# Softmax sums of the last attention units moved to the start of the next unit, and the first weight splits of the feed-forward stage reordered

## The diff under test

In the last three units (29, 30, 31) and behind them, the sums leave `SM` and become a part of their own, `SU`, with a claimed bank of their own; in a unit it stands right behind the first part of `ST`. `SM` is left out of unit 31. The two padding claims at the end fall away. In `plan`, the first weight split (`W`, chunk 0) moves from ahead of unit 31 to behind its last `ST` part, the second (chunk 1) from ahead of `T` to behind it, the third (chunk 2) from ahead of the first `M1` to behind the second; the sums of unit 31 stand ahead of the first `M1`, not behind it.

```diff
-    PAD = 2
+    PAD = 0
...
         out += [("ST", u, 0)] + s_part(0)
+        out += [("SU", u, 0)] * (u > DIRECT)
...
-        out += [("SM", u, 0)] + s_part(3)
+        out += [("SM", u, 0)] * (u <= DIRECT or u + 1 < UNITS) + s_part(3)
...
-    END = [("AV", UNITS - 1, 0), ("PAD", 0, 0), ("SM", UNITS, 0), ("N", UNITS - 1, 0),
+    END = [("AV", UNITS - 1, 0), ("PAD", 0, 0), ("SU", UNITS, 0), ("N", UNITS - 1, 0),
...
-                    freed.append([(mrow_ready, u + 2)] * (u + 1 < UNITS) + [(recip_done, u)] * (u > 0))
+                    freed.append([(mrow_ready, u + 2)] * (u + 1 < UNITS) + [(recip_done, u)] * (0 < u <= DIRECT))
+                elif kind == "SU":
+                    freed.append([(recip_done, u)])
...
-            if kind == "SM":
+            if kind in ("SM", "SU"):
                 bank = claim(n)
                 if 0 < u <= DIRECT:
                     pe.wait_ge(added, POOL_HEADS * u)
-                for kt in () if u <= 0 else ((0,) if u <= DIRECT else range(KT)):
+                sums = u > 0 and kind == ("SM" if u <= DIRECT else "SU")
+                for kt in () if not sums else ((0,) if u <= DIRECT else range(KT)):
...
-            if kind == "SM" and u > 0:
+            if kind == ("SM" if u <= DIRECT else "SU") and u > 0:
                 dve.wait_ge(sums_done, u)
                 dve.reciprocal(rsum[:, :], sums_bank(u - 1)).then_inc(recip_done, 1)
...
     unit(30, ("N", 0, 1), ("WL", 0, 1))
-    m(("ROOT", 0, 0), ("W", 0, 0))
-    out.append((first, first_parts[32]))
+    m(("ROOT", 0, 0))
+    at = [s[:3] for s in first_parts[32]].index(("ST", 31, 3)) + 1
+    out.append((first, first_parts[32][:at]))
+    m(("W", 0, 0))
+    out.append((first, first_parts[32][at:]))
+    m(*[("T", 0, x) for x in range(4)])
     m(("W", 0, 1), ("WL", 0, 2))
-    m(*[("T", 0, x) for x in range(4)])
-    out.append((first, first_parts[33][:1]))
-    m(("W", 0, 2), ("M1", 0, 0))
-    out.append((first, first_parts[33][1:5]))
-    m(*[("M1", 0, x) for x in (1, 2, 3)])
+    out.append((first, first_parts[33][:3]))
+    m(("M1", 0, 0))
+    out.append((first, first_parts[33][3:5]))
+    m(("M1", 0, 1), ("W", 0, 2), ("M1", 0, 2), ("M1", 0, 3))
     m(("WL", 0, 3))
     out.append((first, first_parts[33][5:]))
```

More of the change, by code:

```diff
@@ L172, in step @@
         return out
-    USES = {"S": QT, "Q": 1, "K": 1, "SM": 1, "V": 1, "OUT": 1, "PAD": PAD}
-    END = [("AV", UNITS - 1, 0), ("PAD", 0, 0), ("SM", UNITS, 0), ("N", UNITS - 1, 0),
+    USES = {"S": QT, "Q": 1, "K": 1, "SM": 1, "SU": 1, "V": 1, "OUT": 1, "PAD": PAD}
+    END = [("AV", UNITS - 1, 0), ("PAD", 0, 0), ("SU", UNITS, 0), ("N", UNITS - 1, 0),
            ("NL", UNITS - 1, 0), ("OUT", B - 1, 0), ("OUT", B - 1, 1)]
@@ L200, in attention0 @@
     assert ALL_USES % len(GEN) == 0
-    counts = [k for part in parts for kind, u, x, k in part if kind in ("SM", "PAD") for k in range(k, k + USES[kind])]
+    counts = [k for part in parts for kind, u, x, k in part if kind in ("SM", "SU", "PAD") for k in range(k, k + USES[kind])]
     def filled(n):
@@ L224, in sums_bank @@
     def sums_bank(u):
-        return psum[:, GEN[use_of["SM", u + 1, 0] % len(GEN)], LAT:2 * LAT]
+        use = use_of["SM" if u < DIRECT else "SU", u + 1, 0]
+        return psum[:, GEN[use % len(GEN)], LAT:2 * LAT]
     def staged(m):
@@ L281, in tensor @@
                                        stop=(u <= DIRECT or kt == KT - 1), skip_group_check=True)
-                if u > 0:
+                if sums:
                     mm.then_inc(sums_done, 1)
-                if u + 1 < UNITS:
+                if kind == "SM" and u + 1 < UNITS:
                     for sem, value in freed[use_of["S", u + 1, HPG - 1] + QT - 1]:
```

## The program it belongs to

```python
h = jnp.concatenate([x, latents], axis=1)
q = (latents @ q_w + q_b).reshape(b, k_len, NH, DH)
kv = (h @ kv_w + kv_b).reshape(b, p + k_len, NH, DH, 2)
attn = jnp.einsum('bkhd,bnhd->bhkn', q, kmat) / DH
attn = softmax(where(full_mask, attn, -inf))
attn_out = jnp.einsum('bhkn,bnhd->bkhd', attn, v).reshape(b, k_len, H)
attn_out = attn_out @ out_w + out_b + residual
out = rmsnorm(attn_out, postnorm_w)
out = jax.nn.gelu(out @ mlp_w1 + mlp_b1) @ mlp_w2 + mlp_b2
x = out + residual
...
x = second_cross_attention(x, ctx_2048)        # its result is returned
```

## Baseline

| | |
|---|---|
| median of 3 runs | 1430.01 us (1429.15 to 1433.03) |
| the profiled execution's own time | 1430.61 us |
| its span | 1428.4 us |
| PE busy | 93% of the span |
| DVE, ACT, POOL busy | 56%, 47%, 46% |
| mean granted clock | 0.974 |
| first `ST` matmul of unit 31 | at 551.56 us |
| exponentials of unit 31 (ScalarE) | 555.59 to 559.65 us |
| `T` of the feed-forward stage (PE) | 561.95 to 563.92 us |
| `AV` of unit 31 (PE) | 564.46 to 566.39 us |
| low part of the weights, second chunk (GpSimd) | 565.88 to 570.57 us |
| first `M2` matmul | at 591.46 us |

### One profiled run, no edit

One profiled execution on the slowest core, in us unless ns is written; L12 is line 12 of the kernel. 1 busy time (PEld: TensorE's weight loads), 2 busy tenths in 40 slices (PEclk: granted clock), 3 DMA queues, 4 the chain that ended last, 5 costly groups with the idle time before them and its releaser, 6 DMA issues.

```text
span 1428.4 us, 20468 instructions
## 1 busy us (share of the span) xinstructions
PE 1334.3 (93%) x7822; PEld 882.0 (62%) x7822; DVE 794.9 (56%) x981; ACT 671.3 (47%) x1213; POOL 654.0 (46%) x665
## 2 busy tenths in 40 slices
PE   4789999999999996999999999999999999999987
PEld 4566767777777764778888888764444344443433
DVE  5456666656676667242132321257777776767772
ACT  3234443444444345243223322227676766766664
POOL 3157565666657543251101004421856656646543
PEclk9989999999999999999999999999999999999999
DMA  5325343444434344321102013424447545564341
GB/s 190 102 63 135 87 125 91 107 108 111 125 83 126 88 120 133 133 89 38 51 1 89 1 37 112 63 53 80 107 90 141 109 85 135 98 128 91 63 106 61
DMA packets 71041, 134.00 MB, mean 94 GB/s; under 512 B 17672, under 2 KB 23168, under 8 KB 70944
## 3 DMA queue, kind: packets, MB, share of 16 engines
q1 hardware_dynamic: 62880, 123.15, 35.3%
q0 software_dynamic: 7776, 8.95, 2.3%
q10 hardware_dynamic: 288, 0.59, 0.2%
HBM read 56.11 MB, written 13.17 MB: 49 GB/s over the span
## 4 chain that ended last, share of the span: by engine, by line
PE 58%; DVE 14%; SPq 10%; DMA 8%; ACT 3%; issue 3%; POOL 3%; DVEq 0%; ACTq 0%; POOLq 0%
PE ps L25 13%; PE ps L26 12%; PE ps L27 12%; SPq L213 8%; PE ps L1124 7%; PE ps L1135 6%; DVE a_rsum L408 3%; DMA a_QKS<-a_srcC 3%; DVE a_mx L398 3%; DVE a_hT_lo L387 2%; PE ps L301 2%; PE ps L1105 1%; DMA a_QKS<-a_mrow 1%; ACT a_PT L1208 1%; DMA sums_rows<-a_O 1%
## 5 line engine op out<-in xcount | busy, mean ns | idle before, releaser
L1247 DVE TENSOR_REDUCE a_mx<-ps 128x2 f32<-128x1024 f32 x243 | 293.7, 1221 | 88.5 <-PE ps L1105 88.5
L1208 ACT ACTIVATE a_PT<-ps 128x512 f32<-128x512 f32 x512 | 272.7, 595 | 114.5 <-PE ps L1124 114.0
L1124 PE MATMUL ps<-a_QKS 49*128 49x512 f32 x512 | 199.7, 465 | 20.1 <-DMA a_QKS<-a_mrow 8.9
L398 DVE TENSOR_REDUCE a_mx<-ps 128x1 f32<-128x512 f32 x256 | 162.4, 683 | 95.5 <-PE ps L271 95.3
L1124 PEld LDWEIGHTS ps<-a_QKS 49*128 49x128 f32 x512 | 83.1, 190 | 182.5 <-ACT a_PT L1208 120.5
L1105 PE MATMUL ps<-a_QKS 48*128 48x512 f32 x486 | 189.1, 467 | 3.3 <-DVE a_mx L1247 2.8
L740 DVE TENSOR_TENSOR m_g_lo<-m_g,m_g_hi 128x512 fp32r<-128x512 f32 x64 | 47.4, 741 | 256.8 <-ACT m_g_hi L691 256.4
L359 ACT ACTIVATE a_PT<-ps 128x512 f32<-128x512 f32 x256 | 133.1, 610 | 71.7 <-PE ps L301 71.7
L458 POOL TENSOR_TENSOR a_PT<-a_PT 128x512 f32<-128x512 f32 x112 | 147.7, 1319 | 16.1 <-PE ps L315 16.1
L684 ACT ACTIVATE m_g<-ps,m_b_col 128x512 f32<-128x512 f32 x64 | 44.1, 689 | 234.1 <-PE ps L27 233.9
L1135 PE MATMUL ps<-a_PT,a_V 128*32 128x512 f32 x1024 | 141.1, 624 | 0.2 <-ACT a_PT L1208 0.2
(11 more groups left out here) (149 smaller groups left out, 2564.3 us busy)
## 6 DMA issues: line engine op xcount, KB each, us to landing
a_QKS<-a_srcM SPq DMA_DIRECT2D x128, 128.0 KB, 4.8
a_QKS<-a_srcA SPq DMA_DIRECT2D x126, 96.0 KB, 2.1
a_QKS<-a_srcB SPq DMA_DIRECT2D x126, 96.0 KB, 2.1
a_QKS<-a_srcC SPq DMA_DIRECT2D x126, 96.0 KB, 2.1
a_V<-hT SPq DMA_DIRECT2D x32, 256.0 KB, 3.8
m_stage<-w SPq DMA_DIRECT2D x16, 512.0 KB, 4.8
a_QKS<-a_srcA SPq DMA_DIRECT2D x64, 128.0 KB, 4.4
a_recips<-recips_rows POOLq DMA_DIRECT2D x30, 256.0 KB, 3.7
```

The costliest lines, as they stand in the source:

```text
L398: dve.tensor_reduce(mx[:, q, x:x + 1], psum[:, GEN[(n + q) % len(GEN)], :], AX_X, ALU.max).then_inc(gen_released, 1)
L1124: pe.matmul(psum[:, bank, :], QKS[rows, slot, pair, L + kt * P:L + (kt + 1) * P], QKS[rows, slot, pair, 0:L], start=True, stop=True).then_ ...
L1208: act.activation(PT[:, kt, 2 * a + pair, :], psum[:, c.piece % ST_BANKS, :], ACT.Exp, scale=SCALE).then_inc(ring_done, 1)
L1247: dve.tensor_reduce(mx[:, v % 2, q, pair:pair + 3:2], psum[:, bank:bank + 2, :], AX_X, ALU.max).then_inc(gen_released, 1)
```

## A guess before measuring

It took TensorE's waits at the border, not TensorE itself, as the limit there: -6.7, -2.1 and -1.5 against a 1.9 us wait gave -8.4, less 1.4 for clock and lost overlap: -7, so 1423 us, range 1418.5 to 1427.5.

## Timing with the edit

New time over old: 0.9931, so faster.

| | before | after |
|---|---|---|
| median us, 10 runs each | 1430.85 (1421.83 to 1438.37) | 1421.53 (1411.43 to 1426.97) |
| ratio to before, 95% interval | | 0.9931 (0.9903 to 0.9959) |
| profiled execution, us | 1430.61 | 1411.43 |
| its span, us | 1428.4 | 1409.3 |
| mean granted clock in it | 0.974 | 0.985 |

The account below looks back on a forecast made before the run.

Parts of the forecast that it names:

- the cause was the one named: At the border TensorE waits 3.70 us in unit 31 for exponentials and 3.81 us before the first M1 for transposed rows.
- The four normalizing operations on VectorE take 7.93 us beside GpSimd's splits: At the border before the change, VectorE's four normalizing operations take 7.93 us beside GpSimd's splits.
- unit 31 would start as before: Earlier sums in units 29 and 30 save little, as transposed maxima wait for delayed maxima; unit 31 starts near 551.5.
- Exponentials start near 552.3, pause for the sums and end near 557.7: In unit 31 on ScalarE, with the split gone, exponentials start near 552.3, pause for the sums, end near 557.7.
- the first M1 would start 6.7 us earlier: At the border on TensorE, the first M1 starts near 563.5 instead of 570.21, -6.7 us.
- the sums between the first two M1 leave (-2.1): On TensorE, the sums no longer stand between the first two M1, -2.1 us.
- M1 runs at full clock (-1.5): The first M1 took 4.3 us at a lowered clock where later ones take 2.7, -1.5 us.
- the third M1 waits (1.9): GpSimd, with the residual's 2.86 us ahead, ends split 1 near 570.8, so the third M1 waits about 1.9 us.
- the sum of -8.4: Total of the border's predicted savings and the third M1's wait, -8.4 us, before the deduction.
- The 1.4 us taken off for clock and lost overlap: Deduction of 1.4 us from the predicted saving of 8.4 us, for clock and lost overlap.
- the forecast of -7: Whole kernel: 7 us less, 1423 us, with a chance of 0.84 for faster by over 0.3%.
- TensorE is nearly full from M2 on: From M2 on TensorE is nearly full, so what the border saves should reach the end.

## Afterwards

### Why the prediction was right, and which sizes were off

The change made the kernel faster by 9.3 us in the medians (ratio 0.9931, 0.9903 to 0.9959), and the cause was the one named: at the border between the attention and the feed-forward stage TensorE waited for a chain over ScalarE, VectorE and GpSimd, and the change shortened that chain. Before, TensorE waited 3.70 us for the exponentials of unit 31 and 3.81 us ahead of the first M1; after, 0.97 and 0.75, with a new wait of 1.06 us ahead of the third M1. Counted from the square root on ScalarE to the first M2, 39.28 us became 30.90. Of these 8.38 us, 5.3 are waits and 3.1 are matmuls that no longer ran at the lowered clock.

Most of it lies in the new order of the feed-forward steps: alone it gave 32.05 us, 7.2 of the 8.4, while the early sums alone gave 37.18. By the traces no single move carries it. The first weight split moved alone gave 37.12 us, so 5.07 us of the new order belong to the other moves: the second and third split behind T and the second M1, and the last sums ahead of the first M1. Of these only the last sums were put back by themselves, which cost 1.06 us behind the first M1; the second and third split were not run by themselves, and their share is open. Before, the second split's two ScalarE operations of 1.04 us stood ahead of T's high parts. Timed, the first split moved alone reached 0.9942 (0.9922 to 0.9962), more than the 2.2 us of its trace explain and not to be told from the whole change; that difference stays open.

Put back into the changed kernel, the first split cost 3.46 us; 2.47 of them came back when only GpSimd's half was held until the rows were normalized. These are single executions, and part of both numbers is TensorE's clock: its waits changed by 1.9 us in each case.

"The four normalizing operations on VectorE take 7.93 us beside GpSimd's splits": right, and the runs show it as cause and not as neighbourhood. They took 7.92 us in each of the two runs where GpSimd subtracted at once, and 1.67 or 1.68 us wherever it didn't, with the same code. The Trainium skill, page "SBUF — State Buffer", section "SBUF: two separate sides", says that GpSimd and a VectorE operation of a two-port mode take one shared pair of ports in turn, each for a whole instruction, and that the loser blocks. By that rule, the trace agrees: single ones of these four last up to 2.59 us beside GpSimd operations of 2.35 to 2.55 us, and 0.48 us else.

That unit 31 would start as before, since the earlier sums only delay the maxima: wrong, by 1.3 us. From the start of unit 30 to that of unit 31 it took 13.10 us before and 11.78 after. The delayed maxima are there: the negated row was ready 1.03 us later after the unit's start. But before, AV waited 2.72 us for the scaled output and held TensorE until 551.6, well behind the row's DMA, which was issued at 547.46; now AV waits for nothing. That DMA is now what unit 31 waits for last, and it was short: 1.75 us from issue (547.76) to the matmul that it released (549.51), where one unit earlier, with four transfers issued in the 2 us ahead of it, it had taken 3.1. That AV, and the sums of unit 30 that are meant below, in the trace of the kernel before:

```profile
549.70 1.93 PE L315 MATMUL ps<-a_PT,a_V 128*32 128x256 f32 x32 [2.72 <-DVE a_oscaled L413]
...
558.93 3.09 PE L280 MATMUL ps<-a_PT,a_ones 128*32 128x256 f32 x32
```

"Exponentials start near 552.3, pause for the sums and end near 557.7": two errors that cancel, which is luck. The start leaves out the table load of 1.28 us that stands between the square root and the exponentials, and the pause did not come. The sums ran from 550.18 to 552.11, nearly all of it inside the wait for the square root and the table load, and the eight exponentials ran from 551.87 to 555.90. They ended 5.55 us after the square root's start, where the forecast, with that start at 552.18 as before, had them end after 5.5.

That the first M1 would start 6.7 us earlier: it did so by 7.95 us on the clock of the span, 7.24 counted from unit 29 and 6.12 counted from the square root. That the sums between the first two M1 leave (-2.1), that M1 runs at full clock (-1.5) and the third M1 waits (1.9): together -1.7, measured -2.26 (21.25 to 18.99 us from the first M1 to M2), since the wait was 1.06 us. Putting the sums back cost 1.06 us and not 2.1, since it also took that wait away: two terms of the sum were one trade. So the sum of -8.4 meets the 8.38 us from the square root to M2 only because its two parts miss in opposite ways, -6.7 against -6.12 and -1.7 against -2.26. The clock was also worth more than the 1.5 us counted: besides M1, the sums of unit 30 took 3.09 us before and 1.93 after, and PE's busy time fell by 3.1 in all.

The 1.4 us taken off for clock and lost overlap: nothing of this was lost in the profiled execution, whose granted clock was 1.00 from the square root to M2, against 0.87 before. This deduction, with unit 31's earlier start, is the step that made the forecast of -7 too small against 9.5 at the border. In four of the other runs T followed waits of 1 to 3 us and took 2.85 to 3.65 us instead of 1.97; so a deduction was fair, and 1.4 lies between the 0.9 and 1.7 that it cost there.

That TensorE is nearly full from M2 on, so that what the border saves reaches the end: right. From the first M2 to the last addition of the stage it took 365.6 us in both traces.

### What to carry to other kernels

At a border between two stages, follow the chain over all engines before moving one thing: cutting 6.3 us from VectorE gave 2.2 in the trace while the sums and the second split kept TensorE waiting, and the whole change gave 8.4. Look at what runs on GpSimd while VectorE rewrites rows in SBUF: letting GpSimd start later shortened the border by 2.5 us (one execution of each; 1.9 of them waits of TensorE, the rest its clock). When two profiled executions differ by more than the medians do, set landmarks in both traces and count only the stretch where the code differs; here 9.6 of 19.1 us had nothing to do with the change.

### What the runs showed of the hardware

- The wait of 3.81 us ahead of the first M1 was followed by an M1 of 4.3 us before and of 4.54 us with the first split moved alone, at the lowered clock; after 0.75 us of waiting it took 2.7 us. So here such a wait cost 1.6 to 1.8 us more than its own length. After a wait of 1.60 us, with the early sums alone, that M1 ran at full clock (granted 1.00 from it to M2).
- The lowered clock also came after shorter waits in some executions and not in others: T took 1.97 us with the whole change, 2.85 us with the last sums put back and 3.27 us with the first split put back and GpSimd held, all after 0.97 us of waiting for the same exponentials.
- After the change, ScalarE's switch from the square root to the exponentials is one table load of 1.28 us, with the next activation 0.01 us behind it. The Trainium skill, page "ScalarE: Activation LUTs", section "What ACT_TABLE_LOAD costs", gives about 1.28 us for the load and another 1.38 us of draining. The first agrees; the second does not show here, where the square root ended at 550.56, the load ran from 550.58 to 551.86 and the exponentials began at 551.87; the measurement decides.
